# Causal attention: maximum from scores by query, exponentials of scores by key; layer normalisation by quarters

**Profiler page.** One profiled execution on the slowest core, in us unless ns is written; L12 is line 12 of the kernel. 1 busy time (PEld: TensorE's weight loads), 2 busy tenths in 40 slices (PEclk: granted clock), 3 DMA queues, 4 the chain that ended last, 5 costly groups with the idle time before them and its releaser, 6 DMA issues. The chain is left out here.

```text
span 2687.5 us, 53376 instructions
## 1 busy us (share of the span) xinstructions
PE 2115.3 (79%) x17577; PEld 1191.3 (44%) x17577; DVE 1977.0 (74%) x3727; ACT 1512.2 (56%) x2756; POOL 852.1 (32%) x726
## 2 busy tenths in 40 slices
PE   4748999999968689998557888888888853498555
PEld 2335656565546447885332333333333331266323
DVE  6885655555555784335768999999999968688887
ACT  3435533333367653332348999999999932355332
POOL 5720000000035250004106677677777621111000
PEclk9769999999979899999655555555555566687656
DMA  6352222112140441222103554445445410100000
GB/s 196 80 204 67 66 67 66 66 62 70 59 134 2 151 160 45 68 56 82 39 2 71 91 91 91 93 92 92 91 91 93 91 37 22 32 0 0 32 8 23
DMA packets 377434, 193.82 MB, mean 72 GB/s; under 512 B 305515, under 2 KB 348779, under 8 KB 375147
## 3 DMA queue, kind: packets, MB, share of 16 engines
q1 hardware_dynamic: 374189, 183.16, 27.0%
q0 software_dynamic: 3072, 8.39, 1.0%
HBM read 95.25 MB, written 23.09 MB: 44 GB/s over the span
## 5 line engine op out<-in xcount | busy, mean ns | idle before, releaser
L2209 ACT ACTIVATE qa_e<-qa_S,qa_nb,qa_sq 128x512 uint8<-128x512 f32 (+1 forms) x805 | 709.2, 891 | 15.3 <-DVE qa_nb L2224 8.9
L2220 DVE TENSOR_REDUCE qa_mx<-qa_S 128x1 f32<-128x512 f32 x1024 | 636.9, 682 | 25.3 <-PE qa_S L2175 23.2
L2175 PE MATMUL qa_S<-qa_kT,qa_qb 128*128 128x512 f16 x1024 | 534.6, 609 | 115.1 <-ACT qa_e L2209 104.5
L2151 POOL CAST qa_pT<-qa_eT 128x2048 bf16<-128x2048 uint8 x256 | 483.6, 1891 | 209.7 <-DMA qa_eT<-qa_e 156.3
L2175 PEld LDWEIGHTS qa_S<-qa_kT,qa_qb 128*128 128x128 f16 x1024 | 89.8, 106 | 455.4 <-ACT qa_e L2209 439.9
L969 PE MATMUL moe_G<-hT,moe_W 128*128 (+1 forms) x792 | 193.7, 381 | 7.1 <-DVE moe_zero L937 7.1
L978 PE MATMUL moe_O<-moe_W,moe_ap 128*128 (+1 forms) x1584 | 194.5, 273 | 4.1 <-DVE moe_ap L933 4.1
L2184 PEld LDWEIGHTS qa_O<-qa_V,qa_pT 128*128 128x128 bf16 x4096 | 162.2, 107 | 74.6 <-issue 66.5
L969 PE MATMUL moe_U<-hT,moe_W 128*128 (+1 forms) x792 | 192.9, 380 | 0.0
L909 ACT ACTIVATE moe_ap<-moe_a 128x512 f16<-128x512 f32 x132 | 83.1, 629 | 194.4 <-DVE moe_a L931 194.4
L1112 POOL MEMSET rms_nothing<- 128x512 f16 x1 | 0.5, 524 | 588.5 <-POOLq L2973 588.5
(11 more groups left out here) (425 smaller groups left out, 3638.9 us busy)
## 6 DMA issues: line engine op xcount, KB each, us to landing
moe_wb<-weights_T SPq DMA_DIRECT2D x264, 128.0 KB, 2.8
moe_W<-in_moe_w SPq DMA_DIRECT2D x40, 384.0 KB, 11.6
moe_W<-in_moe_w SPq DMA_DIRECT2D x11, 1152.0 KB, 17.6
moe_xs_rows<-rms_nothing SPq DMA_DIRECT2D x46, 128.0 KB, 1.9
moe_ys_rows<-moe_ys SPq DMA_DIRECT2D x23, 256.0 KB, 2.1
conv_rows<-conv_parts SPq DMA_DIRECT2D x16, 256.0 KB, 2.9
qa_eT<-qa_e SPq DMA_TRANSPOSE x256, 3.1
conv_qst<-conv_rows SPq DMA_DIRECT2D x96, 32.0 KB
```

Of the source, the lines that this page charges most:

```text
L2151: nc.gpsimd.tensor_copy(pT[:, u % RING, :, :].rearrange("p (b r) q -> p b r q", r=2), pairs).then_inc(s_cast, 1)
L2175: nc.tensor.matmul(S[:, bank(m), :], qb[:, g // 2, j, g % 2, :], kT[:, g, q * QW:(q + 1) * QW], start=True, stop=True).then_inc(s_S, 1)
L2209: nc.scalar.activation(e8[:, u % RING, q * QW:(q + n) * QW], S[:, b:b + n, :].rearrange("p b c -> p (b c)"), ACT.Exp, bias=nb[:, u % 2:u % ...
L2220: nc.vector.reduce_max(mx[:, i, q:q + 1], S[:, bank(m + q), :], axis=AXX).then_inc(s_mx, 1)
```

**Timings so far.**

| | us |
|---|---|
| time, median of 3 (2687.53 to 2692.05) | 2691.83 |
| the profiled execution: time | 2689.27 |
| the profiled execution: span | 2687.5 |
| span: PE / VectorE / ScalarE / GpSimd busy | 2115.3 / 1977.0 / 1512.2 / 852.1 |
| causal attention: first instruction, first and last score product, last X written (starts) | 2312.75, 2340.6, 2508.9, 2525.2 |
| 2400 to 2420, inside its tile loop: PE / VectorE / ScalarE / GpSimd busy | 17.96 / 17.29 / 11.28 / 4.20 |
| granted TensorE clock in that stretch, as a share of 2.4 GHz | 0.74 |
| its VectorE groups: maximum / difference / low part of the turned exponentials, over the block | 38.9 / 39.2 / 38.0 |
| its PE groups: mask / scores / turned exponentials / values, over the block | 28.7 / 16.5 / 47.3 / 46.9 |

**Computes.**

```python
x = x + jnp.tanh(g_xattn[3]) * _L3_xattn_ref(_layernorm(x, axis=-1), ctx_2048, ctx_2048)
...
        B, S, _ = query.shape                # S = 128: each block of 128 tokens is a batch entry
        q = query.reshape(B, S, NUM_HEADS, HEAD_DIM).transpose(0, 2, 1, 3)
        k = key.reshape(B, S, NUM_HEADS, HEAD_DIM).transpose(0, 2, 1, 3)
        v = value.reshape(B, S, NUM_HEADS, HEAD_DIM).transpose(0, 2, 1, 3)
...
                scores = jnp.einsum('bhqd,bhkd->bhqk', q, kj) * SCALE
                causal = j0 + k_off > q_idx
                scores = jnp.where(causal[None, None], -jnp.inf, scores)
...
                exp_c = jnp.exp(scores - new_m)
                new_s = s * exp_old + exp_c.sum(axis=-1, keepdims=True)
                out = out * (s / new_s) * exp_old + jnp.einsum('bhqk,bhkd->bhqd', exp_c / new_s, vj)
```

**Patch.** In causal attention the scores are made twice. The first time they are made by query, as before, from three stacked parts, only for the maximum (S1). Its negative is written into one more column of the query stack, and that stack is turned a second time; a column of ones stands in the key stack. The second time (ST) keys are on the partitions and the product has 49 rows, so that it is already shifted by the maximum; ScalarE takes the exponential from PSUM in fp32. Values are fp32 products, four heads at a time in quarters of the output's partitions, with a column of ones for the sum; their result is copied and turned back in fp32. The stacks are built on GpSimd, keys are copied by VectorE, both kinds of queries by ScalarE. Layer normalisation is made with statistics by quarters of the tiles and the normalised tiles on ScalarE: here, in the long convolution, and by NormTransposed (which the kernel before has) in the two blocks that used Transposed. The loops of causal attention are unrolled.

```diff
                 def queries(c):
+                    act.wait_ge(s_shift, c + 1)
+                    for t in range(c * Q, c * Q + Q):
+                        nc.scalar.activation(sh.H[:, t, :], sh.X[:, t, :], ACT.Identity, bias=shift[:, t:t + 1],
+                                             scale=rstd[:, t:t + 1]).then_inc(s_norm, 1)
                     act.wait_ge(s_norm, c * Q + Q)
                     nc.scalar.activation(parts[:, 0, quarter(c), :], sh.H[:, quarter(c), :], ACT.Copy).then_inc(s_qhi, 1)
...
-                def normalise(c):
+                def scales(c):
                     dve.wait_ge(s_std, c + 1)
                     nc.vector.reciprocal(rstd[:, quarter(c)], std[:, quarter(c)]).then_inc(s_rstd, 1)
                     dve.wait_ge(s_rstd, c + 1)
-                    for t in range(c * Q, c * Q + Q):
-                        nc.vector.tensor_scalar(sh.H[:, t, :], sh.X[:, t, :], mv[:, t, 0:1], rstd[:, t:t + 1],
-                                                ALU.subtract, ALU.mult).then_inc(s_norm, 1)
+                    nc.vector.scalar_tensor_tensor(out=shift[:, quarter(c)], in0=mv[:, quarter(c), 0], scalar=-1.0, in1=rstd[:, quarter(c)],
+                                                   op0=ALU.mult, op1=ALU.mult).then_inc(s_shift, 1)
                 def low(c):
...
-                norm = Layernorm(nc, head, sh, "qa_ln")
                 items = [(cT, a["ctxT"]), (wq, a["qa_wq"]), (wk, a["qa_wk"]), (wv, a["qa_wv"]), (wp, a["qa_wp"])]
-                run(nc, Transposed(nc, head, sh, "qa_hT", norm), LoadSplit(nc, head, items, "qa_load"))
+                run(nc, NormTransposed(nc, head, sh, "qa_hT"), LoadSplit(nc, head, items, "qa_load"))
...
     SLOT = 64
+    PARTS = 3 * HD
...
+    HALF = NG // 2
+    CW = 32
+    CG = P // CW
...
+    AHEAD, SHIFTED = 3, 2
+    Q = 4
...
+        qs = sb("qs", [P, 4, NH, SLOT], F16)
+        S1 = ctx.enter_context(nc.psum_tensor("ca_S1", [P, 2, HALF, P], F32))
+        ST = ctx.enter_context(nc.psum_tensor("ca_ST", [P, 2, HALF, P], F32))
...
+                for t in range(NB):
+                    q = sh.H[:, t, :].rearrange("p (h d) -> p h d", d=HD)
+                    k = cx[:, t, :].rearrange("p (h d) -> p h d", d=HD)
+                    pool.wait_ge(s_norm, t + 1)
+                    if t >= 4:
+                        pool.wait_ge(s_T2, t - 3)
+                    for slot in (0, 1):
+                        last = nc.gpsimd.tensor_copy(qs[:, t % 4, :, slot * HD:(slot + 1) * HD], q)
+                    last.then_inc(s_qhi, 1)
+                    pool.wait_ge(s_qhi, t + 1)
+                    nc.gpsimd.tensor_tensor(qs[:, t % 4, :, 2 * HD:3 * HD], q, qs[:, t % 4, :, 0:HD], ALU.subtract).then_inc(s_qlo, 1)
+                    if t % Q == 0:
+                        pool.wait_ge(s_cx[t // Q], 16)
+                    if t >= 2:
+                        pool.wait_ge(s_TK, t - 1)
+                    for slot in (0, 2):
+                        last = nc.gpsimd.tensor_copy(ks[:, t % 2, :, slot * HD:(slot + 1) * HD], k)
+                    last.then_inc(s_khi, 1)
+                    pool.wait_ge(s_khi, t + 1)
+                    nc.gpsimd.tensor_tensor(ks[:, t % 2, :, HD:2 * HD], k, ks[:, t % 2, :, 0:HD], ALU.subtract).then_inc(s_klo, 1)
+                    if t >= 4:
+                        pool.wait_ge(s_O, 2 * (t - 3))
+                    nc.gpsimd.tensor_copy(vx[:, t % 4, :, 0:HD], k).then_inc(s_vx, 1)
...
                 def exponentials(t, r):
+                    act.wait_ge(s_ST, 2 * t + r + 1)
+                    if t:
+                        act.wait_ge(s_O, 2 * (t - 1) + r + 1)
+                    nc.scalar.activation(E[:, r, :, :, :], ST[:, :, :, :], ACT.Exp, scale=SCALE).then_inc(s_E, 1)
...
+                for c in range(NB // Q):
+                    deviations(c)
+                    if c < 2:
+                        normalise(2 * c)
+                        normalise(2 * c + 1)
+                act.wait_ge(s_mask, 2)
+                nc.scalar.activation(mask[:, :, :, :], maskf[:, :, :, :], ACT.Copy).then_inc(s_mask16, 1)
+                normalise(4)
+                for t in range(AHEAD):
+                    queries(t)
+                shifted_queries(0)
+                for t in range(NB):
+                    exponentials(t, 0)
+                    if t + AHEAD < NB:
+                        queries(t + AHEAD)
+                    exponentials(t, 1)
+                    if t + 1 < NB:
+                        shifted_queries(t + 1)
+                    if t + 5 < NB:
+                        normalise(t + 5)
...
+                def maxima(t, r):
+                    dve.wait_ge(s_S1, 2 * t + r + 1)
+                    out = m[:, t % 2, r * 8:(r + 1) * 8].rearrange("p (i j) -> p j i", j=2)
+                    nc.vector.reduce_max(out, S1[:, :, :, :], axis=AXX).then_inc(s_max, 1)
+                def negated(t):
+                    dve.wait_ge(s_max, 2 * t + 2)
+                    nc.vector.tensor_scalar(qs[:, t % 4, :, PARTS], m[:, t % 2, :], -1.0, None, ALU.mult).then_inc(s_neg, 1)
+                def keys(t):
+                    dve.wait_ge(s_TK, t + 1)
+                    if t >= 4:
+                        dve.wait_ge(s_ST, 2 * (t - 3))
+                    nc.vector.tensor_copy(kT[:, t % 4, :, :], TQ[:, :, :]).then_inc(s_kT, 1)
...
+                def evacuate(t):
+                    dve.wait_ge(s_O, 2 * t + 2)
+                    if t:
+                        dve.wait_ge(s_B, t)
+                    nc.vector.tensor_copy(oT[:, :, :], O[:, :, :]).then_inc(s_oT, 1)
...
+                scales(NB // Q - 1)
+                keys(0)
+                for t in range(SHIFTED):
+                    maxima(t, 0)
+                    keys(t + 1)
+                    maxima(t, 1)
+                    negated(t)
+                for t in range(NB):
+                    if t:
+                        output(t - 1)
+                    if t + SHIFTED < NB:
+                        maxima(t + SHIFTED, 0)
+                    if t + AHEAD < NB:
+                        keys(t + AHEAD)
+                    if t + SHIFTED < NB:
+                        maxima(t + SHIFTED, 1)
+                        negated(t + SHIFTED)
+                    evacuate(t)
+                output(NB - 1)
...
+                def turn(out, stack, done):
+                    for g in range(NG):
+                        last = nc.tensor.transpose(out[:, g, :], stack[:, 2 * g:2 * g + 2, :].rearrange("p h s -> p (h s)"), sh.identh[:, :])
+                    last.then_inc(done, 1)
...
+                def masked(out, side, r, rows_used, left, right, done):
+                    for j in range(2):
+                        nc.tensor.matmul(out[:, j, :, :], sh.ident16[:, :], mask[:, side, :, :], start=True, stop=False, skip_group_check=True)
+                    for i in range(HALF):
+                        for j in range(2):
+                            rows = slice(j * SLOT, j * SLOT + rows_used)
+                            last = nc.tensor.matmul(out[:, j, i, :], left[rows, r * HALF + i, :], right[rows, r * HALF + i, :],
+                                                    start=False, stop=True, skip_group_check=True)
+                    last.then_inc(done, 1)
+                def scores(t, r):
+                    if r == 0:
+                        pe.wait_ge(s_qT, t + 1)
+                        pe.wait_ge(s_kT, t + 1)
+                    if 2 * t + r:
+                        pe.wait_ge(s_max, 2 * t + r)
+                    masked(S1, 0, r, PARTS, qT[:, t % 2, :, :], kT[:, t % 4, :, :], s_S1)
+                def shifted_scores(t, r):
+                    if r == 0:
+                        pe.wait_ge(s_q2, t + 1)
+                    if 2 * t + r:
+                        pe.wait_ge(s_E, 2 * t + r)
+                    masked(ST, 1, r, PARTS + 1, kT[:, t % 4, :, :], qT2[:, t % 2, :, :], s_ST)
+                def values(t, r):
+                    if r == 0:
+                        pe.wait_ge(s_vx, t + 1)
+                        if t:
+                            pe.wait_ge(s_oT, t)
+                    pe.wait_ge(s_E, 2 * t + r + 1)
+                    for pair in range(2):
+                        for c in range(CG):
+                            i, j = pair * 2 + c // 2, c % 2
+                            h = 2 * (r * HALF + i) + j
+                            last = nc.tensor.matmul(O[c * CW:(c + 1) * CW, r * 2 + pair, :], vx[:, t % 4, h, :], E[:, r, j, i, :],
+                                                    start=True, stop=True, skip_group_check=True)
+                    last.then_inc(s_O, 1)
+                def turned_back(t):
+                    pe.wait_ge(s_oT, t + 1)
+                    if t:
+                        pe.wait_ge(s_on, t)
+                    for b in range(CG):
+                        last = nc.tensor.transpose(B[:, b, :, :].rearrange("p c s -> p (c s)"), oT[:, b, :], sh.ident[:, :])
```

(193 more changed lines are left out.)

76 lines of the change are left out of this document (20 added, 56 removed).

**Outcome.** Faster: a run takes 3.1% less time than it did.

The kernel after takes 2605.0 us (median; 2604.02 to 2606.83), beside 2690.27 us before in the same comparison: a ratio of 0.9687, 95% interval 0.9675 to 0.9699, or 85 us less.

The account below looks back on a forecast made before the run. With VectorE relieved, PE alone was to pace the causal loop. Loop 27, head 5, Transposed steps 16 and convolution 1 us made 49 us off, 2643 us, 8 in 10 between 2612 and 2672.

Parts of the forecast that it names:

- VectorE and PE were both nearly full and waited on each other: Causal tile loop before: VectorE 17.29 and PE 17.96 of 20 us busy, each waiting on the other; 11.2 us a tile.
- PE alone sets the pace once VectorE is relieved: Causal tile loop: with 4.8 us a tile taken off VectorE, PE sets the pace, GpSimd and ScalarE below it.
- The tile's time: Causal attention loop: 9.5 us a tile after the change, from 8.5 us estimated plus 1 us of waits; before 11.2 us.
- TensorE's term: PE's work per causal tile: 11 us at 1.2 GHz, estimated as 8.5 us with the granted clock at 0.74.
- a list of 11 us of work at 1.2 GHz: PE per causal tile: four halves at 1.5 us, three turns at 1.0, fp32 products about 0.9, four fp32 turns about 1.
- The waits: Causal tile loop: PE waits 1 us a tile for the shifted queries.
- The loop's gain: Causal attention loop: 27 us off in 16 tiles, at 9.5 us a tile.
- The head: Start of causal attention (2312.75 to 2340.6): normalisation by quarters shortens it, clearing, stacking and a second score tile take most back; 5 us off.
- The two Transposed steps: Two Transposed steps of 25 us become NormTransposed of 17 us, and what follows waits for them: 16 us off.
- The convolution: Long convolution: gains 1 us at most.
- The strongest way to the other side: Causal loop: score waits keep PE at 1.2 GHz, 11 us plus 3 us waits a tile, about 2715 us; slower 0.05.

**Why the prediction was wrong.**

The main cause of the outcome is that causal attention no longer gives VectorE 4.8 us of passes a tile (the difference of scores and maximum, and the low fp16 part of the turned exponentials). VectorE's busy time went from 9.1 to 4.8 us a tile, and the block from 212.9 to 145.6 us, 67 of the 85 us. Two runs bracket it. With the difference and the low part left out of the old loop, and its TensorE instructions kept (its output is then not that of causal attention, and the exponential waits for one step less), the block fell to 165.9 us, 47 us of the 67. With four VectorE passes a tile over 128x1024 elements put into the new loop ahead of the copy of its output, and its TensorE instructions kept, the block went back to 213.8 us. So with VectorE loaded in this way the new TensorE work is worth nothing, and with VectorE free it and the rest of the change in the block are worth the remaining 20 us.

- That VectorE and PE were both nearly full and waited on each other, and that PE alone sets the pace once VectorE is relieved: right. In the loop after, PE is busy for 87% and VectorE for 69%, and PE's one wait of note is for a copy of ScalarE.
- The tile's time, forecast as 9.5 us, measured 7.26 us, is the step that failed, and in it TensorE's term: 8.5 us forecast, 6.5 us measured (71.6 us of PE in the 80 us from 2340 to 2420). It was a list of 11 us of work at 1.2 GHz, brought to 8.5 us with the granted clock of before, 0.74; after the change the clock was 1.00. With the four passes put back into the new loop, the same TensorE instructions ran at a clock of 0.78 and took 7.65 us a tile; in the kernel after they took 5.99 us (both over the 15 tiles between the first and the last output, the lighter last ones with them). That factor of 1.28 makes 8.3 us of the 6.5 us, so 8.5 us is near what this work costs at the old clock. The clock of before was carried over to a loop whose waits the change took away, and for the most part those waits had set it: the old loop's granted clock was 0.76 with PE busy for 85%, and the same TensorE work without VectorE's difference and low part ran at 0.91.
- That 8.5 us is so near is in part luck, as two errors in it work against each other. 11 us at 1.2 GHz are 7.4 us at a clock of 0.74, not 8.5. And the list was too short: it had 0.9 us for the 16 fp32 products at 1.2 GHz, read from a row of 16 records; those were 8 products, of 128 or 256 columns and at 2.4 GHz. In the kernel after, the 16 products are busy for 1.28 us a tile at 2.4 GHz. The waits were near: 1 us forecast, 0.76 us a tile measured, 0.54 us of it for the shifted queries.
- The loop's gain, forecast as 27 us, measured 69 us from the first exponential to the end. Of that, 16 x (11.2 - 7.26) = 63 us is the pace; the rest is argued only: two tiles of scores are made ahead of the loop, so that its last two tiles are lighter.
- The head, forecast as 5 us off, became 1.5 us longer (31.0 to 32.5 us up to the first exponential). The normalisation by quarters brought the first scores 12 us forward, and the two tiles of scores that now run ahead of the first exponential, at 1.2 GHz, took it back. The mechanism was named, its size too small by 6.5 us.
- The two Transposed steps, forecast as 16 us off: 8.3 us each in the traces, 16.6 us. Right. With causal attention changed alone the kernel took 2624.2 us (a ratio of 0.9752, 0.973 to 0.9773) and with everything 2605.0 us (0.9687), which by the ratios leaves 17 us for them and the convolution together.
- The convolution, forecast as 1 us at most: not measurable, its end lay at 151.2 to 162.4 us over six profiled executions.
- The strongest way to the other side was that waits between single-buffered scores and their readers keep PE at 1.2 GHz. It did not come about. Moving the turn of the shifted queries behind the values of the second half raised the loop's one wait of note from 0.54 to 1.12 us; the clock stayed at 1.00 and the time of the block rose by 9.3 us. The way exists, through another wait: with the four passes in the loop, PE waited 2.7 us a tile for VectorE's copy of the output (38.3 us in 14 tiles), the clock fell to 0.78 and the block took 213.8 us.

In the old loop the clock changed within a tile. Windows of 1 us of the kernel before (PE, its weight loads, VectorE, ScalarE and GpSimd, then the granted clock):

```profile
2401.00:2402.00 1.00, 0.84 (x10) 0.72 (x10) 1.00 (x2) 1.00 (x2) 0.00 (x0) 1.00 0.00 0
2402.00:2403.00 1.00, 1.00 (x13) 0.82 (x13) 0.97 (x2) 0.03 (x1) 0.00 (x0) 0.73 0.00 0
2403.00:2404.00 1.00, 1.00 (x13) 0.98 (x12) 0.97 (x3) 0.48 (x1) 0.00 (x0) 0.50 0.00 0
```

The Trainium skill, "TensorE: Matmul & The Clock Gate", Part 1 (What's actually happening), states that the clock gate gives one of two levels, half and full, and sets it by how busy TensorE has been. On the two levels this case's traces agree: the 0.76 of the old loop is a mixture of stretches at 0.50 and at 1.00, and the new loop holds 1.00 in each 10 us from 2340 to 2440. So a mean of 0.74 means about half of the time at each level. On the other half of the statement, the busy share that the profile counts does not foretell the level, as the last section shows.

**What to carry to other kernels.**

The mean clock of a loop is not a property of its work: with other waits the same TensorE instructions ran at 0.76 and at 0.91 in the old loop, at 0.78 and at 1.00 in the new one. When a change takes away the waits, cost TensorE's new work at the full clock as well as at the old one, and let the two bound the range. Here the same list of 11 us at 1.2 GHz with 1 us of waits gives 6.5 us a tile at the full clock and 8.4 us at 0.74; 7.26 us was measured. Where two engines are both above 80% busy and wait on each other, find out which of the two loads is the limit by dropping work from one engine at a time: here PE, busy for 85%, needed 9.26 us a tile for what it did in 7.55 us as soon as VectorE was free. And look at what stands ahead of an engine's short copies that another engine waits for: with 2.5 us of passes that nothing reads in front of one copy of 0.68 us, PE stood still for 3.1 us. That the copy ahead of the passes would have helped was not tried.

**What the runs showed of the hardware.**

A busy TensorE did not always keep its clock. In the old loop with VectorE's difference and low part left out, it fell to 1.2 GHz with PE busy for 0.99 or more of each of the five microseconds before. Windows of 1 us (columns as above):

```profile
2405.00:2406.00 1.00, 1.00 (x19) 0.88 (x16) 0.00 (x0) 1.00 (x2) 0.00 (x0) 1.00 0.00 0
2406.00:2407.00 1.00, 1.00 (x14) 0.81 (x13) 0.00 (x0) 1.00 (x2) 0.00 (x0) 1.00 0.00 0
2407.00:2408.00 1.00, 1.00 (x12) 0.95 (x13) 0.68 (x2) 0.93 (x2) 0.00 (x0) 0.66 0.00 0
2408.00:2409.00 1.00, 1.00 (x7) 1.00 (x6) 0.97 (x2) 0.91 (x1) 0.98 (x3) 0.50 0.00 0
```

Timeline of the same stretch, what PE did before and during the fall:

```profile
2403.66 1.08 PE L2609 MATMUL ca_O<-ca_vx,ca_eT 128*128 x24
2404.75 0.62 PE L2591 MATMUL ca_TQ<-identh,ca_qs 128*128 128x128 f16 x8
2405.20 1.93 PE L2609 MATMUL ca_O<-ca_vx,ca_eT 128*128 x24
2407.04 0.81 PE L2591 MATMUL ca_TQ<-identh,ca_ks 128*128 128x128 f16 x8
```

These are products of 17 columns and transposes, and PE counts as busy in each. With the four VectorE passes in the new loop the clock fell while PE stood still: 2.3 us into one wait (2401 to 2402 has 0.66) and 1.3 us into the next (2411 to 2412 has 0.78). The new loop, with 28 transposes a tile, stays at 1.00. What brought the clock down in the stretch above was not tried.

VectorE and GpSimd slowed each other. With the four VectorE passes, of two SBUF inputs each, in the new loop, GpSimd's casts of the queries took 1036 ns on average instead of 400, and its subtraction 1134 instead of 673. In the convolution after the change, VectorE's new product of 128x4 elements (`shift`) took 0.46 to 1.68 us, and in NormTransposed of the first mixture 0.16 us; a GpSimd pass over 768 columns ran beside the slow one:

```profile
35.18 1.81 POOL L305 TENSOR_TENSOR conv_A<-conv_Sc,conv_toep 128x768 f32<-128x768 f32 x1 [5.92 <-ACT conv_Sc L263]
35.33 1.68 DVE L324 SCALAR_TENSOR_TENSOR conv_shift<-conv_mv,conv_rstd 128x4 f32<-128x4 f32 x1
```

The Trainium skill, "SBUF — State Buffer", SBUF: two separate sides, describes a port pair that VectorE and GpSimd share as an exclusive lock, taken by VectorE instructions with two SBUF inputs or by a GpSimd instruction, whichever starts first. Both measurements agree with it: the small instruction, which started second, ends with GpSimd's long one (36.99 and 37.01 us).
